# A fused attention and feed-forward kernel: the loop over batches written out, the causal mask of the maxima moved from TensorE to VectorE, and the units of maxima and of outputs given fixed places

**Profile.** The page is one execution under the profiler, slowest core; times in us unless marked ns, Lnnn a source line. Parts: engine busy times, 40 slices in busy tenths (PEclk is TensorE's granted clock), DMA queues, the critical chain, the costliest instruction groups (busy, mean ns, idle before and its releaser), DMA issues. The chain is left out here.

```text
span 1629.0 us, 30478 instructions
## 1 busy us (share of the span) xinstructions
PE 1497.6 (92%) x9050; PEld 726.0 (45%) x9050; DVE 1099.3 (67%) x1749; ACT 953.6 (59%) x2103; POOL 446.8 (27%) x563
## 2 busy tenths in 40 slices
PE   5979988999998998998998998999998999999995
PEld 3546533343343343343333333433423566656664
DVE  3212258778776776776776776777752688878875
ACT  3536521767666766766766666676676455545442
POOL 5424310111123213212213313313324262222222
PEclk9989976999999999999999999999999999999998
DMA  4887771123363373382382373374371532101001
GB/s 133 265 279 250 262 228 29 58 58 114 99 113 87 96 148 85 96 160 76 99 160 72 109 156 69 94 167 79 91 115 50 112 75 92 45 21 52 26 27 39
DMA packets 166778, 178.57 MB, mean 110 GB/s; under 512 B 26397, under 2 KB 135784, under 8 KB 166632
## 3 DMA queue, kind: packets, MB, share of 16 engines
q1 hardware_dynamic: 166632, 176.70, 42.4%
HBM read 109.79 MB, written 66.06 MB: 108 GB/s over the span
## 5 line engine op out<-in xcount | busy, mean ns | idle before, releaser
L784 DVE TENSOR_REDUCE a_mx<-a_ps_m 128x1 f32<-128x640 f32 (+6 forms) x704 | 700.0, 1027 | 234.2 <-PE a_ps_m L857 233.5
L764 ACT ACTIVATE a_probs<-a_ps_s 128x512 f32<-128x512 f32 (+3 forms) x1536 | 641.2, 498 | 307.5 <-PE a_ps_s L911 300.5
L852 PE MATMUL a_ps_m<-s_ks,s_qs 96*128 96x512 bf16 (+3 forms) x1536 | 396.9, 343 | 38.2 <-DVE a_mx L784 24.7
L911 PE MATMUL a_ps_s<-s_qs,s_ks 99*128 99x512 bf16 (+3 forms) x1536 | 388.7, 332 | 27.0 <-issue 16.9
L719 POOL TENSOR_SCALAR_AFFINE_SELECT a_probs<-a_probs 128x512 f32<-128x512 f32 x256 | 163.2, 637 | 733.9 <-ACT a_probs L764 733.9
L887 PE MATMUL a_ps_o<-a_probs,s_vq 128*32 128x512 f32 (+3 forms) x3072 | 329.6, 501 | 0.7 <-POOL a_probs L719 0.7
L852 PEld LDWEIGHTS a_ps_m<-s_ks,s_qs 96*128 96x128 bf16 x1536 | 127.5, 100 | 295.9 <-DVE a_mx L784 143.2
L911 PEld LDWEIGHTS a_ps_s<-s_qs,s_ks 99*128 99x128 bf16 x1536 | 127.8, 98 | 193.8 <-ACT a_probs L764 102.0
L857 PE MATMUL a_ps_m<-s_mask,s_ident 128*128 128x128 bf16 (+2 forms) x864 | 206.2, 239 | 0.0
L1395 PE MATMUL f_ps_o<-f_w,f_hm 128*128 128x256 f32 (+1 forms) x640 | 152.4, 386 | 0.9 <-DVE f_y L1302 0.9
L226 DVE TENSOR_TENSOR p_rest<-p_ps_qk,h_space 128x512 f32<-128x512 f32 x64 | 44.2, 691 | 154.8 <-ACT h_space L251 154.8
(11 more groups left out here) (120 smaller groups left out, 1132.9 us busy)
## 6 DMA issues: line engine op xcount, KB each, us to landing
qk_parts<-h_space SPq DMA_DIRECT2D x64, 384.0 KB, 2.9
s_qs<-qk_parts SPq DMA_DIRECT2D x192, 128.0 KB, 2.8
s_ks<-qk_parts SPq DMA_DIRECT2D x192, 128.0 KB, 2.8
v_rows<-h_space SPq DMA_DIRECT2D x16, 896.0 KB, 5.4
s_vq<-v_rows SPq DMA_DIRECT2D x32, 448.0 KB, 4.0
f_x_in<-in_L_attn_x_dram SPq DMA_DIRECT2D x16, 512.0 KB, 6.2
heads_out<-a_o_sb SPq DMA_DIRECT2D x128, 64.0 KB
f_x_in<-in_L_attn_x_dram SPq DMA_DIRECT2D x8, 1024.0 KB, 8.6
```

The source lines that it names most:

```text
L764: act.activation(probs[:, st % PB, h, 0:width], ps_s[:, n % BANKS, 0:width], ACT.Exp, scale=SCALE).then_inc(exps[h % 2], 1)
L784: dve.tensor_reduce(mx[:, e, heads[0]:heads[-1] + 1, qt], span(i), AX_X, ALU.max)\
L852: last = pe.matmul(out, qs[0:TROWS, j, h, q], ks[0:TROWS, j, h, s:s + wide], start=k == 0, stop=mask is None)
L911: pe.matmul(ps_s[:, n % BANKS, 0:width], ks[0:MROWS, j, h, kt * P:(kt + 1) * P], qs[0:MROWS, j, h, q0:q0 + width], start=True, stop=True)\
```

**Starting point.**

| | us |
|---|---|
| median of 3 runs | 1630.11 (1629.15 to 1633.2) |
| profiled execution | 1630.98, its span 1629.0 |
| busy: PE, DVE, ACT, POOL | 1497.6, 1099.3, 953.6, 446.8 |
| projection, up to about | 223 |
| start: maxima of two slots | 223 to 274 |
| 32 slots of attention | 274 to 1252 |
| feed-forward | 1252 to 1629 |

**Computes.**

```python
qkv = jnp.einsum('bsd,ndh->bnsh', x, W_qkv)
q, k, v = jnp.split(qkv, 3, axis=-1)
attn = jnp.einsum('bnqh,bnkh->bnqk', q, k) * scale
mask = -1e10 * (1.0 - jnp.tril(jnp.ones((S, S))))
attn = jax.nn.softmax(attn + mask, axis=-1)
out = jnp.einsum('bnqk,bnkh->bnqh', attn, v)
```

**Change tried.** The loops of all engines over batches are written out; VectorE and TensorE get no registers in their waits. `take_max` keeps one reduction for the q tiles 0 and 1; for the others it takes one `tensor_tensor_reduce` for each head, which adds a constant row block `causal` (zeros, and -4e10 above the diagonal in the last 128 columns) to the unit's scores, writes the sums to `shown` (a tile of the stage behind, unused so far) and gives their maximum. `banks` asks for no mask product there. GpSimd makes `causal` first, and VectorE waits for it before its first maximum. `SHARE` and `part` go; `UNIT_AT` and `OUT_AT` give each unit and each step's output products a place among the 48 scores. A whole number n is ahead of score n; n + 0.5 is ahead of it too, but behind output products at n. `residual.invert` moves from behind the first step's units to behind unit `TURN` and its cut.

```diff
--- before.py
+++ after.py
@@ -566,14 +566,11 @@
         TURN = 2
         UNITS.insert(TURN, (tuple(range(QUAD)), 0))
         NU = len(UNITS)
-        COLS = [len(heads) * ((qt + 1) * P + P) for heads, qt in UNITS]
-
-        WIDTHS = [160 + min(CHUNK, (c + 1) * CHUNK - kt * P) for c, kt in STEPS]
-        ENDS = []
-        for st in range(NST):
-            due = sum(COLS) * sum(WIDTHS[:st + 1]) // sum(WIDTHS)
-            ENDS.append(sum(sum(COLS[:i + 1]) <= due for i in range(NU)))
-        SHARE = [range(a, b) for a, b in zip([0] + ENDS, ENDS)]
+
+
+
+        UNIT_AT = [0, 2.5, 4, 6, 7, 11.5, 13.5, 16, 19, 20.5, 22, 23.5, 25, 27, 29.5, 32, 33, 35, 36.5, 39.5, 43, 44.5]
+        OUT_AT = [4, 8, 12, 15, 19, 23, 29, 32, 35, 40, 44, 47]
         PB = 3
         BANKS = 3
         RBANKS = 2
@@ -582,6 +579,8 @@
 
         probs = sb("a_probs", [P, PB, QUAD, CHUNK], F32)
         mx = sb("a_mx", [P, 2, QUAD, TILES], F32)
+        causal = sb("a_causal", [P, SEQ], F32)
+        shown = head.xm
         mrow = sb("a_mrow", [QUAD * TILES, PARTS, P], BF16)
         mrest = sb("a_mrest", [QUAD * TILES, P], F32)
         ones = residual.aw_sb[:, 0, 0:P]
@@ -594,6 +593,8 @@
 
         rows_made = sem("a_rows_made")
         rows_max = sem("a_rows_max")
+        max_turn = sem("a_max_turn")
+        causal_made = sem("a_causal_made")
         max_t = sem("a_max_t")
         max_split = sem("a_max_split")
         max_sent = sem("a_max_sent")
@@ -621,10 +622,9 @@
                 return [(tiles[k][:, :, P:width], [(tiles[k][:, n, :], heads[2 * k + n], 0) for n in range(2)])
                         for k in range(RBANKS)]
             if qt < CT:
-                return [(unit[:, k, width - P:width], [(unit[:, k, 0:width], h, 0)]) for k, h in enumerate(heads)]
-            own = width - CHUNK
+                return [(None, [(unit[:, k, 0:width], h, 0)]) for k, h in enumerate(heads)]
             return [(None, [(unit[:, 0, :], heads[0], 0)]),
-                    (unit[:, 1, own - P:own], [(unit[:, 1, 0:own], heads[0], CHUNK)])]
+                    (None, [(unit[:, 1, 0:width - CHUNK], heads[0], CHUNK)])]
 
         def span(i):
 
@@ -633,15 +633,8 @@
             if qt < 2:
                 return unit.rearrange("p k q -> p (k q)")[:, 0:QUAD * width].rearrange("p (n k) -> p n k", k=width)
             if qt < CT:
-                return unit[:, :, 0:width]
-            return unit.rearrange("p k q -> p (k q)")[:, 0:width]
-
-        def part(share, g):
-
-
-            n = len(share)
-            at = sorted(([2, 4, 2, 4, 1, 4] + n * [4])[:n])
-            return [i for i, a in zip(share, at) if a == g]
+                return [unit[:, k, 0:width] for k in range(len(heads))]
+            return [unit.rearrange("p k q -> p (k q)")[:, 0:width]]
 
         def step_shape(st):
 
@@ -688,12 +681,16 @@
                 send_max(0, 0)
                 turn(0, False)
                 turn(1, False)
-                with sp.Fori(2, BATCH - 1) as b:
+                for b in range(2, BATCH - 1):
                     turn(b, False)
                 turn(BATCH - 1, True)
 
             @block.gpsimd
             def _(pool):
+                pool.memset(causal[:, :], 0.0).then_inc(causal_made, 1)
+                pool.wait_ge(causal_made, 1)
+                pool.affine_select(out=causal[:, SEQ - P:SEQ], in_=causal[:, SEQ - P:SEQ], compare_op=ALU.is_ge,
+                                   fill=NEG, base=0, pattern=[[-1, P]], channel_multiplier=1).then_inc(causal_made, 1)
                 pool.memset(ones, 1.0).then_inc(sum_ones, 1)
                 head.constants(pool)
                 runs = P // HEADS
@@ -728,7 +725,7 @@
 
                 turn(0, False)
                 turn(1, False)
-                with pool.Fori(2, BATCH - 1) as b:
+                for b in range(2, BATCH - 1):
                     turn(b, False)
                 turn(BATCH - 1, True)
 
@@ -772,7 +769,7 @@
                 act.activation(wide, ps_o[:, 0:D].rearrange("p (n i) -> p n i", i=HD), ACT.Copy)\
                    .then_inc(wsum_kept, 1)
                 turn(0)
-                with act.Fori(1, BATCH) as b:
+                for b in range(1, BATCH):
                     turn(b)
                 keep_o(SLOTS - 1, (QUADS - 1) % 2, 1, sent_before(BATCH - 1, QUADS - 1))
 
@@ -781,8 +778,18 @@
                 def take_max(v, e, i):
                     heads, qt = UNITS[i]
                     dve.wait_ge(rows_made, NU * v + i + 1)
-                    dve.tensor_reduce(mx[:, e, heads[0]:heads[-1] + 1, qt], span(i), AX_X, ALU.max)\
-                       .then_inc(rows_max, 1)
+                    if qt < 2:
+                        dve.tensor_reduce(mx[:, e, heads[0]:heads[-1] + 1, qt], span(i), AX_X, ALU.max)\
+                           .then_inc(rows_max, 1)
+                        return
+                    if not isinstance(v, int):
+                        dve.sem_inc(max_turn, 1)
+                    width = (qt + 1) * P
+                    for k, (h, row) in enumerate(zip(heads, span(i))):
+                        taken = dve.tensor_tensor_reduce(
+                            out=shown[:, i % 2, k * CHUNK:k * CHUNK + width], in0=row, in1=causal[:, SEQ - width:SEQ], scale=1.0, scalar=LOWEST,
+                            op0=ALU.add, op1=ALU.max, accum_out=mx[:, e, h, qt:qt + 1])
+                    taken.then_inc(rows_max, 1)
 
                 def split_max(v):
 
@@ -800,6 +807,7 @@
                     dve.tensor_tensor(mrow[:, 2, :], mrest[:, :], mrow[:, 1, :], ALU.subtract)\
                        .then_inc(max_split, 1)
 
+                dve.wait_ge(causal_made, 2)
                 for v in range(2):
                     for i in range(NU):
                         take_max(v, v, i)
@@ -812,22 +820,19 @@
                         more = not (last and j + 2 >= QUADS)
                         after = not (last and j == QUADS - 1)
                         later = not (isinstance(b, int) and b == 0)
-                        for st in range(NST):
+                        for i in range(NU):
                             if more:
-                                for i in SHARE[st]:
-                                    take_max(t + 2, j % 2, i)
-                                    if i == TURN:
-                                        split_max(t + 1)
-                            elif after and st == 0:
+                                take_max(t + 2, j % 2, i)
+                            if after and i == TURN:
                                 split_max(t + 1)
-                            if later and j == 2 and st == 0:
+                            if later and j == 2 and i == TURN:
                                 residual.invert(dve, b - 1)
 
                 turn(0, False)
                 dve.wait_ge(wsum_cut, 2)
                 dve.tensor_reduce(residual.wsum[:, :], wide.rearrange("p n i -> p i n"), AX_X, ALU.add)\
                    .then_inc(wsum_done, 1)
-                with dve.Fori(1, BATCH - 1) as b:
+                for b in range(1, BATCH - 1):
                     turn(b, False)
                 turn(BATCH - 1, True)
                 head.normalize(dve)
@@ -900,34 +905,37 @@
                         if more:
 
                             pe.wait_ge(loaded[jm], LOADS * (b + 1 + (j + 2) // QUADS))
-                        for st, (c, kt) in enumerate(STEPS):
+                        for n in range(QUAD * NST + 1):
+                            for i in range(NU):
+                                if more and UNIT_AT[i] == n:
+                                    rows(t + 2, jm, i)
+                            if n == 2 * QUAD and after and not more:
+                                pe.wait_ge(rows_max, NU * SLOTS)
+                                turn_max(t + 1, (j + 1) % 2)
+                            for st in range(NST):
+                                if OUT_AT[st] == n and st:
+                                    products(t, j, st - 1)
+                                    if not after and st <= CHUNKS * KC:
+                                        head.transposes(pe, ps_m[:, (st - 1) // RBANKS, (st - 1) % RBANKS, :],
+                                                        (st - 1) // KC, (st - 1) % KC, ident)
+                                elif OUT_AT[st] == n and before:
+                                    products(t - 1, (j - 1) % QUADS, NST - 1)
+                            for i in range(NU):
+                                if more and UNIT_AT[i] == n + 0.5:
+                                    rows(t + 2, jm, i)
+                            if n == QUAD * NST:
+                                break
+                            st, h = divmod(n, QUAD)
+                            c, kt = STEPS[st]
                             off, width = step_shape(st)
                             q0 = c * CHUNK + off
-                            for h in range(QUAD):
-                                n = QUAD * st + h
-
```

(27 more changed lines are left out.)

**Effect.** Faster: a run takes 4.5% less time than it did.

The changed kernel takes 1557.33 us (median of four runs, 1555.34 to 1558.2) against 1630.84 us for the kernel before (1629.15 to 1633.2): a ratio of 0.9547, 95% interval 0.953 to 0.9563. It saves 73.5 us; the forecast, 1547, had it save 84. The profiled execution spans 1555.6 us.

What follows compares the result with a forecast made beforehand. TensorE was taken to bound attention's slots, VectorE second. Span 1629.0 - 25.5 (loops) - 66 (slots) + 4 (reciprocal) + 4 (start) = 1545.5 us, median 1546.6; range 1519 to 1596, chance 0.8.

Steps and rivals of the forecast that it cites:

- Loops: Attention's batch loops written out: batches 1 to 6 become like batch 0, -25.5 us (bounds 0 and -25.5).
- rival A: The forecast itself: TensorE still bounds attention, slots of 27.3 to 28.2 us, 1534 to 1561 us; chance 0.50.
- rival B: VectorE becomes the bound, accumulator output costing 0.16 us or more: slots 28.5 to 29.3 us, 1574 to 1598; chance 0.19.
- the forecast's own sign of being wrong: Attention slots under 27 or over 28.5 us would mean that waits, not masks, carried the time.
- Masks: 24 mask products a slot leave TensorE: 1.4 us of turns plus 0.35 of gaps before scores, 1.75 us a slot.
- rival E: The mask's time is handed to other waits (exponentials, buffers): slots stay at 29.9 us, 1617 us; chance 0.06.
- Places: Fixed places for units cut TensorE's waits for maxima by 0.45 us a slot; moved output products cost 0.
- VectorE: Masked maxima: 0.08 us per accumulator output, VectorE needing 25.4 us a slot (23.5 to 27.3), fitting under TensorE.
- rival F: Slower: VectorE's masked maximum streams slower than one column a cycle, VectorE 35.5 us a slot, 1805 us; chance 0.06.
- The start: Before the first score: more VectorE work and a wait for GpSimd's memset and select, +4 us (0 to +8).
- The reciprocal: Moved behind the cut on VectorE, with units queued behind it: +4 us over 7 batches (0 to 8).
- The signs: Listed: mask products 864 to 96, batches 111 us apart, no issue gaps, full clock, maxima waits 0.3 to 0.5 us a slot.

Runs made afterwards that it cites:

- e_loops: The kernel before with only the attention stage's loops over batches written out; 1603.66 us.
- e_loops_places: The kernel before with loops written out and units and outputs at the new places, mask products left on TensorE; 1578.13 us.
- a_copy_later: The changed kernel with ScalarE's copy of the last slot's outputs one exponential later and places drawn up anew for that; 1525.61 us.
- a_half_exp: The changed kernel with exponentials over half of each score's columns, the rest of the probabilities zero; 1528.51 us.

**Why the prediction was right, and where it was off.**

- **Loops: right.** -25.5 foretold, -26.3 and -26.4 measured, without and with the other two parts; neither a gap nor the half clock is left.
- **TensorE still bounds: right.** It is busy 448.50 of 454 us in batches 2 to 5, and plain maxima change nothing. But the slot of 28.35 us is above the 27.3 to 28.2 that rival A allows and 0.15 us below both rival B's 28.5 and the forecast's own sign of being wrong.
- **Masks: the mechanism right, the term too large.** I wrote 1.75 us a slot. Of it the 24 turns of 0.06 us (1.4) were right: 1.34. The 0.35 for small gaps before scores was wrong: those gaps are waits for ScalarE, and stayed or grew. Of the 1.34 about 0.6 came back as waits (1.15 to 1.76 us in the table, 0.48 of it for ScalarE), so 0.7 net, 20.8 us in all. That is rival E at half strength. I had set it aside because ScalarE is busy only 83 of 120 us; the mean over a slot was the wrong evidence. Three buffers span three scores, and over such a stretch ScalarE can fall behind whatever its mean. The half exponentials show it: with them the masks are worth 1.15 us a slot.
- **Places: too small a term, from two errors.** 0.45 us a slot foretold for the units, 0 for the outputs; 0.85 to 0.93 measured together. The waits for maxima went, and by more than 0.45: from 23.5 us to 2.4 in the waits view (e_loops, e_loops_places), from 32.3 to 3.1 with the masks moved. But with the outputs at their old places the units' new ones bring 4.1 us, not 13.5, since waits for exponentials take their place. The outputs' new places I priced at 0, looking only for what could make them late. Putting them back costs 23.7 us. "Cost 0" weighed the product's own operands, and not what a group of matmuls does for the queues around it. Had the places brought only what was foretold, the forecast would have been some 24 us too low.
- **VectorE: over-priced, without effect.** I took 0.08 us for an accumulator's output and 25.4 us a slot; it is 0 and 23.1, and plain maxima change nothing. Rival B's 0.16 us and rival F's slow stream do not occur. F's row was misread, too: 1834 ns for L1267 is the mean of 14 operations from 1272 to 3156 ns whose median is 1284, little over a reduction's 1224, with both streams in SBUF.
- **The start: +4 foretold, nothing measured** (slot 0 begins at 274.07 in both), in part because VectorE's work is no dearer. The memset takes 0.96 us, the select 0.29, and the first maximum starts when they are done, 0.6 us after the 224.32 at which VectorE's first one started before:

```profile
223.47 0.96 POOL L690 MEMSET a_causal<- 128x1024 f32 x1 [5.81 <-POOLq L127]
224.58 0.29 POOL L692 TENSOR_SCALAR_AFFINE_SELECT a_causal<-a_causal 128x128 f32<-128x128 f32 x1
...
224.90 0.82 DVE L789 CUSTOM_DVE_ANT_0 h_space<-a_ps_m,a_causal 128x640 f32<-128x640 f32 x1 [9.14 <-POOL a_causal L692]
```

- **The reciprocal: +4 foretold, about 0 measured.** The third slot of a batch takes 28.6 us against 28.28 for its neighbours, but with only the loops taken out it is also 0.28 us longer. With half exponentials it is 0.84 us longer, so with full ones other waits cover most of it, before the change as behind it.
- **The sum.** The masks' term was too large by 1.05 us a slot, the places' too small by some 0.45: 30 x 0.6 = 18 us short. The reciprocal and the start gave back 8. That is the 10 us between 1547 and 1557.3. The time lies in rival A's 1534 to 1561 while the slot does not lie in A's slots, because those 8 us did not come. That the kernel would be much faster rested on sound steps; the nearness of the number is in good part luck, errors that cancel.
- **The signs.** Mask products, clock and missing gaps came as listed. The wait at unit 4 came, 0.31 us, but it is for the cut of the maxima, which `rows` waits for there; units behind scores wait 0.64 us in all, over the 0.3 to 0.5 that were named. Batches 113.4 us apart, not 111, were the sign that the masks' term was short.

What stays open: how much dearer VectorE's work may become before it limits; what the new places of the outputs bring while the units keep their old ones; and what each single group carries.

**What to carry to other kernels.**

When work leaves the engine that bounds, ask of each following instruction what it waits for next, over as many steps as there are buffers; an engine's mean busy share does not answer that. Where several queues meet in one stream, the places of the work were worth more (28 us in the change, and about as much again in a_copy_later, some 6 to 8 us of that for one copy of 0.6 us) than 768 instructions removed (21 us). Take a slot apart by the starts of instructions, since records longer than their turns hide waits of a tenth of a microsecond from the waits view.

**What the runs showed of the hardware.**

- A VectorE operation with an accumulator output, here an addition and a maximum over PSUM and SBUF, takes what a plain reduction takes (1222 and 1224 ns for 1024 columns); the 82 ns record of the accumulator's read runs beside the next operation. A memset of one column adds as little (0.46 us of busy time for 95, and nothing to the run).
- Waits of weight loads (PEld) for the exponentials came to 183 us in a_half_exp, where the matmuls waited some 6 us for them (0.19 us a slot).
- A group of eight float32 output products takes 0.36 us for 128 columns and 1.00 for 512, from its first start to the next instruction's, and adds 0.09 us to the step ahead of it: 0.24 us over its columns, 2.8 us a slot.
- With three score buffers, a ScalarE that is busy 83 of 113 us costs TensorE 0.7 to 0.8 us a slot: so much goes when the exponentials take half the columns (56.63 us of 110).
